# Writing out the layer loop and reading each layer's weights where they lie

**Profiler page.** How to read it: one execution, slowest core, us unless ns; L and a number is a source line. 1 busy time by engine, 2 the same in 40 slices (tenths; PEclk the granted TensorE clock), 3 DMA queues, 4 the chain that set the end, 5 groups by cost and what they waited for, 6 DMA issues and landing times.

```text
span 533.2 us, 11094 instructions
## 1 busy us (share of the span) xinstructions
PE 478.8 (90%) x3179; PEld 399.0 (75%) x3180; DVE 387.6 (73%) x1343; ACT 264.7 (50%) x565; POOL 262.9 (49%) x349
## 2 busy tenths in 40 slices
PE   6998889999999999996999999996999999999610
PEld 4886666667888898884898888884888888986410
DVE  4668888888777777774677777775577777786896
ACT  3823244444555555661556565661466555655630
POOL 4472388886454444441444443442345344434664
PEclk9999999999999999997999999998999999999665
DMA  9999411115111010111011010111011011113213
GB/s 255 235 114 260 131 35 36 36 36 92 51 57 43 34 57 31 56 59 35 22 45 56 31 61 32 55 61 40 6 56 61 32 56 37 55 37 104 65 39 119
DMA packets 48844, 36.30 MB, mean 68 GB/s; under 512 B 13960, under 2 KB 39888, under 8 KB 48784
## 3 DMA queue, kind: packets, MB, share of 16 engines
q1 hardware_dynamic: 45824, 29.73, 22.0%
q0 software_dynamic: 2432, 5.02, 2.9%
q10 hardware_dynamic: 528, 0.79, 0.4%
HBM read 14.85 MB, written 9.84 MB: 46 GB/s over the span
## 4 chain that ended last, share of the span: by engine, by line
PE 70%; POOL 10%; DVE 8%; issue 7%; DMA 2%; ACT 1%; SPq 0%; DVEq 0%; POOLq 0%
PE bank L1358 9%; PE bank L1284 7%; PE bank L1264 7%; POOL x_slots L550 6%; PE pair L1405 4%; PE pair L1387 4%; PE pair L1429 4%; PE bank L1442 4%; PE bank L1295 4%; PE bank L1296 4%; PE bank L1297 4%; PE pair L1383 4%; PE pair L1431 3%; PE bank L1322 3%; PE bank L1356 2%
## 5 line engine op out<-in xcount | busy, mean ns | idle before, releaser
L577 POOL TENSOR_TENSOR zhat<-zhat,lg_l 128x512 f32<-128x512 f32 x31 | 40.7, 1312 | 109.6 <-PE bank L1331 109.5
L1358 PE MATMUL bank<-f_l,G_sb 128*128 128x128 f32 x512 | 74.7, 279 | 0.0
L780 ACT ACTIVATE y_sb<-bank,gn_bi,gn_sc 128x512 f32<-128x512 f32 x32 | 24.9, 778 | 96.3 <-DVE gn_bi L1120 96.3
L1358 PEld LDWEIGHTS bank<-f_l,G_sb 128*128 128x128 f32 x512 | 69.1, 196 | 1.4 <-issue 1.4
L629 POOL DMA_INDIRECT y_rows<-yt,tile_ids x39 | 40.4, 1036 | 58.3 <-DVE yt L1166 44.8
L775 ACT ACTIVATE uT_h<-bank 128x512 fp32r<-128x512 f32 x32 | 19.1, 597 | 98.9 <-PE bank L1341 98.9
L1264 PEld LDWEIGHTS bank<-moe_w,h_T 128*128 128x128 f32 x312 | 39.7, 191 | 15.0 <-issue 15.0
L465 POOL TENSOR_TENSOR ln_rs<-ln_ve,half_neg 128x4 f32<-128x4 f32 x32 | 33.1, 1034 | 30.6 <-DVE ln_ve L804 30.4
L686 ACT ACTIVATE h_T<-bank,w_t 128x128 f32<-128x128 f32 x156 | 44.6, 375 | 4.8 <-PE bank L1284 4.8
L1284 PE MATMUL bank<-xtT,w_t 128*128 128x128 f32 x320 | 44.9, 283 | 0.2
L752 ACT ACTIVATE G_sb<-bank,par 128x512 f32<-128x512 f32 x64 | 42.7, 700 | 3.2 <-PE bank L1322 1.4
(11 more groups left out here) (196 smaller groups left out, 1241.9 us busy)
## 6 DMA issues: line engine op xcount, KB each, us to landing
w_t<-moe_w SPq DMA_DIRECT2D x41, 258.0 KB, 2.3
xt<-x_slots SPq DMA_DIRECT2D x41, 65.0 KB, 1.8
x_slots<-moe_w SPq DMA_DIRECT2D x1, 2644.5 KB, 21.8
x_sb<-in_L_attn_x SPq DMA_DIRECT2D x8, 256.0 KB, 6.0
moe_w<-in_L_ffn_w SPq DMA_DIRECT2D x1, 2048.0 KB, 19.9
moe_w<-y_rows SPq DMA_DIRECT2D x8, 256.0 KB, 5.2
out<-moe_w SPq DMA_DIRECT2D x8, 256.0 KB, 2.2
all_f<-in_L_attn_Wf SPq DMA_DIRECT2D x2, 512.0 KB, 4.5
```

The costliest lines, as they stand in the source:

```text
L1358: last = mm(bank[7][:, at_c], G_sb[:, k, at_c], f2_l[:, k, :], start=False, stop=k == 1)
```

**Old kernel.**

| | us |
|---|---|
| median of 3 runs | 535.2 (534.99 to 535.72) |
| profiled execution, span | 533.2 |
| TensorE matmuls busy | 478.8 (90%) |
| TensorE weight loads busy | 399.0 (75%) |
| VectorE busy | 387.6 (73%) |
| ScalarE busy | 264.7 (50%) |
| GpSimd busy | 262.9 (49%) |
| executed instructions | 11094 |

**Task.**

```python
def block(h, p):                       # scanned over L = 4 layers; x is (B=8, S=512, D=128), f32
    r = _retention(h, wk)              # causal (q k^T) v, each row over its clipped sum
    a, gate = split(r @ w1 + b1)
    m = _groupnorm1(a * silu(gate) @ w2 + b2, gg, gb)
    y = m + h
    f = gelu(y @ wf1 + bf1) @ wf2 + bf2
    return _layernorm(f + y, lg, lb)

xn = _layernorm(x)
s = scan(block, xn, params)
# 8 experts, top 1: each token goes through the expert with the highest router probability
g = silu(expert_w * (gelu(xn @ w1[e] + b1[e]) @ w2[e] + b2[e]))
out = x + s * g
```

**Change tried.** The `Fori` over layers becomes a Python loop on all five engines, so that `l` is an integer everywhere, every wait is for a constant and every slice of a layer is fixed; what is still found at run time is the number of a tile's expert. The working copies, the functions that fill them and their semaphores are gone; each reader takes its layer's part of the tensor that was loaded or made at the start. Where a working copy had waited for an input, the first reader now waits for it. `alone`, which raised a counter after some waits, becomes a plain wait.

```diff
-        m_l = sb("m_l", [P, D])
-        w_l = sb("w_l", [P, 2, 2 * D], f32r)
...
-        par = sb("par", [P, NPAR])
...
-        def alone(eng, s, v):
-
-
-            eng.wait_ge(s, v)
-            if not isinstance(v, int):
-                eng.sem_inc(passed, 1)
-
         def steps(eng, step, turns, width, lag):
 
-            for t in range(width):
-                step(0, t)
-            with eng.Fori(1, turns) as l:
+            for l in range(turns):
                 for t in range(width):
                     step(l, t)
             for t in range(lag):
...
+
+        PARTS = [("w", 0), ("f1", 0)] + [("w", l) for l in range(1, L)] + [("f1", l) for l in range(1, L)]
+
+        def parts_made(what, l):
+
+            return 2 * (PARTS.index((what, l)) + 1)
...
             def load_tile(j, k):
 
 
-                if not isinstance(j, int):
-                    alone(sp, pe_xt, j - TILE_LAG + 1)
+                need(sp, pe_xt, j - TILE_LAG + 1 if j >= TILE_LAG else 0)
...
-            with sp.Fori(1, L) as l:
+            for l in range(1, L):
                 for k in range(TURN_TILES):
                     load_tile((l - 1) * TURN_TILES + TILE_LAG + k, k)
...
-            def set_w(l):
-                need(pool, pe_a, l * B)
-                need(pool, th_done, l * B)
-                need(pool, gg_done, l * B)
-                need(pool, act_done, l * B)
-                pool.tensor_copy(par[:, GATE_B:VAL_B + 1], all_par[:, l, GATE_B:VAL_B + 1])
-                pool.tensor_copy(w_l[:, :, :], all_w[:, l, :, :]).then_inc(w_set, 1)
...
-                if not ends and t in (0, 1, 2, B - 1):
-                    if not (first and t == 1):
-                        {0: set_w, 1: set_f1, 2: set_ln, B - 1: set_m}[t](l)
...
-            with pool.Fori(1, L) as l:
+            for l in range(1, L):
                 for t in range(B):
                     step(l, t)
...
-                if t == (B - 2 if first else 1) and not ends:
-                    act.wait_ge(w_split, 1 if first else 2)
-                    act.activation(f1_parts_l[:, :, :], f1_parts[:, l, :, :], ACT.Copy).then_inc(f1_parts_set, 1)
...
                     if parted(l, t):
-                        parts_product(bank[3 + k], f1_parts_l, cols, y_h, y_l, pe_f1)
+                        parts_product(bank[3 + k], f1_parts[:, li], cols, y_h, y_l, pe_f1)
                     else:
-                        mm(bank[3 + k][:, :], f1_l[:, cols], y_sb[:, :], start=True, stop=True).then_inc(pe_f1, 1)
+                        mm(bank[3 + k][:, :], all_f1[:, li, cols], y_sb[:, :], start=True, stop=True).then_inc(pe_f1, 1)
...
-                    if b == 0:
-                        pe.wait_ge(m_set, w[2] + 1)
-                    mm(pair[:, 0, :], m_l[:, :], hT[:, b, :], start=True, stop=True).then_inc(pe_q, 1)
+                    mm(pair[:, 0, :], next_m[:, li, :], hT[:, b, :], start=True, stop=True).then_inc(pe_q, 1)
```

More of the change, by code:

```diff
@@ L210, in retention_moe_kernel @@
         scattered = sem("scattered")
-        m_set, w_set, w2_set = sem("m_set"), sem("w_set"), sem("w2_set")
-        f1_set, f2_set, ln_set = sem("f1_set"), sem("f2_set"), sem("ln_set")
         pe_S, pe_q, pe_A, pe_u, pe_uT = sem("pe_S"), sem("pe_q"), sem("pe_A"), sem("pe_u"), sem("pe_uT")
@@ L221, in retention_moe_kernel @@
         gn_done, y_done, G_done = sem("gn_done"), sem("y_done"), sem("G_done")
-        z_half, part_made, w_split = sem("z_half"), sem("part_made"), sem("w_split")
-        f1_parts_set, uT_split, y_high, y_split = sem("f1_parts_set"), sem("uT_split"), sem("y_high"), sem("y_split")
+        z_half, part_made = sem("z_half"), sem("part_made")
+        uT_split, y_high, y_split = sem("uT_split"), sem("y_high"), sem("y_split")
         z_done, hg_done, htok_done, hT_done = sem("z_done"), sem("hg_done"), sem("htok_done"), sem("hT_done")
@@ L234, in retention_moe_kernel @@
         e_s, e_last, dve_out, pool_out = sem("e_s"), sem("e_last"), sem("dve_out"), sem("pool_out")
-        out_done, passed = sem("out_done"), sem("passed")
+        out_done = sem("out_done")
         block = ctx.enter_context(nc.Block())
@@ L293, in turns_before @@
         def turns_before(l, t, place):
-            if isinstance(l, int) and l == 0:
+            if l == 0:
                 return sum(at < (t, place) for at in FIRST_TURNS)
@@ L302, in parted @@
         def parted(l, t):
-            return turn(l, t, EARLY) is not None and not (isinstance(l, int) and l == 0)
+            return turn(l, t, EARLY) is not None and not (l == 0)
         def parted_steps(l, t):
@@ L388, in _ @@
             sp.wait_ge(filled_out, 32)
-            sp.wait_ge(w_split, 1)
+            sp.wait_ge(part_made, parts_made("w", L - 1))
             sp.dma_start(moe_w2[:, :, :, :].rearrange("p e k d -> p (e k) d"),
@@ L472, in _ @@
                 pool.tensor_tensor(x_rs[:, of_b], x_ve[:, of_b], half_neg[:, :], ALU.pow).then_inc(x_rstd, 1)
-            def set_m(l):
-                need(pool, pe_q, (l + 1) * B)
-                pool.tensor_copy(m_l[:, :], next_m[:, l, :]).then_inc(m_set, 1)
-            def set_w(l):
-                need(pool, pe_a, l * B)
-                need(pool, th_done, l * B)
-                need(pool, gg_done, l * B)
-                need(pool, act_done, l * B)
-                pool.tensor_copy(par[:, GATE_B:VAL_B + 1], all_par[:, l, GATE_B:VAL_B + 1])
-                pool.tensor_copy(w_l[:, :, :], all_w[:, l, :, :]).then_inc(w_set, 1)
[L487 to L509, removed]
             pool.wait_ge(prod_done, L)
-            pool.tensor_copy(m_l[:, :], next_m[:, L - 1, :]).then_inc(m_set, 1)
             parts = [0]
@@ L530, in _ @@
             split_w(0)
-            pool.wait_ge(par_done, 1)
-            pool.wait_ge(w2_in, 16)
             pool.wait_ge(f1_in, 16)
-            pool.wait_ge(f2_in, 16)
             pool.wait_ge(ln_in, 32)
@@ L541, in scatter @@
             def scatter(l, t, place):
-                if not (isinstance(l, int) and l == 0 and t in SCATTERS):
+                if not (l == 0 and t in SCATTERS):
                     return
@@ L566, in step @@
             def step(l, t):
[L567 to L570, removed]
+                first = l == 0
+                ends = l == L
                 w = at(l, t, 3, B, LB)
-                if w and w[0] is not LB - 1:
-                    n, b, _ = w
-                    if b == 0:
-                        pool.wait_ge(ln_set, w[2] + 1)
+                if w and w[0] != LB - 1:
+                    n, b, li = w
                     pool.wait_ge(pe_zT, n + 1)
                     pool.tensor_tensor(zhat[:, b % 2, :, :], zhat[:, b % 2, :, :],
-                                       lg_l[:, :].unsqueeze(1).broadcast_to([P, C, D]), ALU.mult)\
+                                       all_lg[:, li, :].unsqueeze(1).broadcast_to([P, C, D]), ALU.mult)\
                         .then_inc(hg_done, 1)
@@ L581, in step @@
                     pool.tensor_tensor(htok[:, b * C:(b + 1) * C, 0:D], zhat[:, b % 2, :, :],
-                                       lb_l[:, :].unsqueeze(1).broadcast_to([P, C, D]), ALU.add)\
+                                       all_lb[:, li, :].unsqueeze(1).broadcast_to([P, C, D]), ALU.add)\
                         .then_inc(htok_done, 1)
@@ L602, in step @@
                     ln_pow(w[0], w[1])
-                if first and t == 1:
-                    set_f1(l)
                 if first and t == B - 1:
@@ L626, in tile_rows @@
                 pool.tensor_copy(tile_ids[q][:, :], slot_ids[:, bass.ds(j - TILE_LAG, 1)]).then_inc(ids_set, 1)
-                alone(pool, ids_set, j - TILE_LAG + 1)
-                alone(pool, yt_done, j - TILE_LAG + 1)
+                pool.wait_ge(ids_set, j - TILE_LAG + 1)
+                pool.wait_ge(yt_done, j - TILE_LAG + 1)
                 pool.indirect_dma_start(y_rows[:, :], bass.IndirectOffsetOnAxis(ap=tile_ids[q][:, :], axis=0),
@@ L647, in _ @@
                         split_w(l)
-                    pool.sem_inc(w_split, 1)
-                if t == B - 1:
-                    pool.sem_inc(w_split, 1)
             pool.wait_ge(ids_in, 16)
-            with pool.Fori(1, L) as l:
+            for l in range(1, L):
                 for t in range(B):
@@ L692, in gate @@
                 if w := at(l, t, 1, B, LB):
-                    act.wait_ge(pe_g, w[0] + 1)
-                    act.activation(th_sb[:, :], bank[3][:, :], ACT.Tanh, bias=par[:, GATE_B:GATE_B + 1],
+                    n, b, li = w
+                    if n == 0:
+                        act.wait_ge(par_done, 1)
+                    act.wait_ge(pe_g, n + 1)
+                    act.activation(th_sb[:, :], bank[3][:, :], ACT.Tanh, bias=all_par[:, li, GATE_B:GATE_B + 1],
                                    scale=0.5).then_inc(th_done, 1)
-                    act.activation(gg_sb[:, :], bank[3][:, :], ACT.Identity, bias=par[:, GATE_B:GATE_B + 1],
```

(90 more changed lines are left out.)

**Outcome.** Faster: a run takes 3.3% less time than it did.

| | before | after |
|---|---|---|
| median, us | 535.1 (534.67 to 535.72, 4 runs) | 517.47 (517.37 to 518.17, 4 runs) |
| span of the profiled execution, us | 533.2 | 515.4 |
| executed instructions | 11094 | 9900 |

The ratio is 0.967, with a 95% interval of 0.9652 to 0.9689: 17.6 us faster.

The account below looks back on a forecast made before the run. From the first loop pass on, TensorE was taken to set the time. 535.2 - 15.75 (passes) - 1.06 (gap at loop end) - 0.3 (layer 0 copy) = 518.1 us; predicted 518.0 us, range 510 to 524.

Parts of the forecast that it names:

- Passes without the jump take 114.3 us, 15.75 us less in all: Layer loop, TensorE: written out, passes two and three last as long as pass one, saving 7.61 + 8.14 us.
- the sum: Whole kernel: 15.75 us from the passes, 1.06 behind the loop and 0.3 in layer 0, taken from 535.2 us.
- The 1.06 us forecast behind the loop: At 487.05 us, where the loop ends: the gap called issue should go, saving 1.06 us.
- One gap of 3.1 to 3.5 us at the jump, and a slow clock for the rest of the excess: Heads of passes two and three: TensorE gaps of 3.14 and 3.52 us, then a stretch at granted clock 0.50.
- the imagined gaps in straight code: Inside written-out passes: six gaps of 3.14 us, each with 4.5 us of slow clock, would cost 46 us.
- Layer 0 gives 0.3 us, one copy behind a gap of GpSimd's own: Layer 0, GpSimd on the chain: one copy goes, saving 0.3 us; its 11.53 us gap at 49.73 us stays.
- The copies count for nothing: In the loop, weight and parameter copies go but none lies on the chain: 0 us counted.
- The longer code adds no traffic and doesn't run dry: Instruction queues, 0.54 and 0.22 MB: each pass seems loaded anew already, so written-out code adds no traffic.
- The rival time of 564 us: Straight code runs dry inside the passes, costing 46 us against 17 saved; chance of slower 0.03.
- Its milder form: Straight code: one gap of GpSimd's kind, 11.53 us, would still leave a gain; no separate chance given.

**Why the prediction of 518.0 us was right, and which steps missed.**

The forecast was 518.0 us, and 517.47 was measured. **The main cause is TensorE's own jump from the end of the loop's body back to its head**, taken twice. With the loop left on TensorE alone and written out on the other four engines, the kernel took 535.03 us, as much as before (535.38 beside it). With it written out on all five engines and the working copies kept, it took 519.02.

**Passes without the jump take 114.3 us, 15.75 us less in all: the mechanism held.** The lengths were read from pass one, which is entered without a jump back. After the change, passes two and three are 8.13 and 8.72 us shorter. Measured from the step before the jump to the step behind it, the two jumps cost 7.64 and 7.99 us, 15.63 together. The rest comes from steps elsewhere that became a little shorter; pass one too fell from 114.29 to 113.90 us. With the copies kept and the loop written out it was 113.84, so that this part belongs to the writing out.

**That 518.0 lies so near to 517.47 is in part luck.** Against the sum's 17.1 us, the span fell by 17.8. The 1.06 us forecast behind the loop were not there (that stretch became 0.09 longer). In their place came 1.10 more in passes two and three, 0.39 in pass one and 0.35 in layer 0, which the sum didn't have.

**One gap of 3.1 to 3.5 us at the jump, and a slow clock for the rest of the excess: wrongly divided.** The chain of waits of the kernel before shows two gaps at the jump:

```profile
364.62 3.52 issue
368.14 0.58 PE pair L1383 x3
368.72 1.76 issue
```

I counted only the first. At the two jumps the gaps are 5.05 and 5.28 us, and the slow clock is 2.59 and 2.71. The sum wasn't touched, as it went by whole passes. But the price of the imagined gaps in straight code used 4.5 us of slow clock for each, which is too much. That the clock is a matter of idling, not of jumping, was tried: with the loop written out and TensorE held for 3.21 us by a wait for a transfer, the granted clock fell to 0.50 as well, and 1.92 us were lost on top.

**The gap of 1.06 us behind the loop should go: missed, it was worth nothing.** The kernel before, in its chain of waits:

```profile
485.79 0.17 DVE gn_m L1009
...
487.05 1.06 issue
...
488.15 1.03 POOL ln_rs L465
```

From `gn_m` to GpSimd's `ln_rs` this takes 2.36 us, and in the kernel after it takes 2.36 us too (467.90 to 470.26). The gap was none of the loop's end. The view of waits of the kernel before has it as a wait for VectorE, which makes the input of `ln_rs`:

```profile
POOL ln_rs L465 <- DVE ln_ve L804: 1.1, 1, 1.1
```

VectorE has that input ready at 488.07 us before and at 470.19 after, 0.1 us ahead of `ln_rs` both times.

**Layer 0 gives 0.3 us, one copy behind a gap of GpSimd's own: too small, and not by that path.** It gave 0.65 us. The 11.53 us at 49.73 us are no gap of GpSimd's own but its wait for VectorE's `gn_ve`, and no copy lies between that wait and the scattering. Six copies run just before it; they take 1.4 us of GpSimd's time, in which it would otherwise have waited. What they cost is on VectorE, whose small operations beside them were slower (before, then after):

```profile
48.43 0.39 DVE L1117 TENSOR_TENSOR gn_d<-par,gn_m 128x1 f32<-128x1 f32 x1
...
48.31 0.15 DVE L1052 TENSOR_TENSOR gn_d<-all_par,gn_m 128x1 f32<-128x1 f32 x1
```

With the copies kept and the loop written out it took 0.39 us again. `gn_ve` then starts 0.44 us sooner in the kernel after (60.62 against 61.06 us), about 0.3 of them from here. The rest of the 0.65 isn't traced.

**The copies count for nothing: not settled as to size, and not quite so in layer 0 (above).** By the medians they are worth 1.5 us of the 17.6 (519.02 with them, 517.47 without), and in the traces pass one starts 0.90 us later with them (128.68 against 127.78) and the two later passes take 0.55 us longer each. The intervals of the ratios, 0.9659 to 0.971 and 0.9652 to 0.9689, overlap. Which copy holds up what inside the passes isn't shown.

**The longer code adds no traffic and doesn't run dry: held.** The queues that load instructions moved 0.62 MB instead of 0.76, for 9,900 executed instructions instead of 11,094. In the written-out passes, the view of waits shows no gap between TensorE's matmuls. The rival time of 564 us, from gaps inside the passes, had nothing behind it. Its milder form took 11.53 us for the size of one such gap on GpSimd; that was the wait for VectorE.

**Why the jump costs that much.** A taken jump as such is cheap: with short loops of one matmul in the written-out kernel, six jumps taken on TensorE, the time rose by 1.86 us, and the eight added matmuls alone make 1.78. The long jump goes back over a whole pass of 114 us. One queue of instruction loads made 33 wherever TensorE looped and 27 wherever it was written out, so these are TensorE's. With TensorE alone in a loop it made three from 238 to 250 us, against one with the loop written out: one of them started between 241 and 242 us, before the gap of 3.36 us, and one between 245 and 246, ahead of the gap of 1.36 us. So the runs point to instructions that have to be loaded again, once for each gap; that the engine waited for just these loads is argued from their times, not shown. The Trainium skill, "Runtime: NRT & Kernel Launch", Instruction fetch mechanics, states such a rule: "Branching breaks sequential prefetch", and a jump outside what is held waits for a load. By that rule the written-out kernel has no such wait and a short loop has none either, and both traces agree. The 16 KiB that this section of the Trainium skill gives for one block fit the 0.02 MB of one load here. Open is why a second load, and with it a second gap, comes after three matmul records. With 128 empty instructions ahead of the code, so that the head of the loop lay elsewhere, the kernel took 534.52 us, with gaps of 3.49 and 1.23 us three records apart as before.

**What to carry to other kernels.**

A loop whose body is long pays for each jump back, here 7.6 to 8.0 us beside passes of 114 us. The price is that of the busiest engine, behind which the others' gaps hide. Writing out the other four engines brought nothing (535.03 us against 535.38); writing out TensorE alone brought the time to 522.91, most of the way to the 519.02 of all five. Compare a pass that is entered without a jump back with one that isn't, step by step, and the price can be read off the trace before anything is changed. A piece called issue on the chain need not be a gap of that engine: two of those read here (1.06 and 11.53 us on GpSimd) were waits for VectorE, as the view of waits says, and the change took neither away.

**What the runs showed of the hardware.**

- TensorE and VectorE each have a gap of their own at a long jump back: 2.4 and 2.5 us on VectorE, against two on TensorE, of 3.1 to 3.5 and 1.2 to 1.9 us. VectorE's showed only once TensorE no longer jumped, and that kernel was 3.9 us slower than one with no jumps.
- TensorE idle for 3.21 us brought its granted clock from 1.00 to 0.50, and the time lost on top was 1.92 us; behind the two gaps of a jump, 5.05 us together, it was 2.59.
- The clock can also fall with no idle time of TensorE's in the record. In layer 0 of the kernel after, from 45 to 48 us, TensorE was busy for all 3.00 us at a granted clock of 0.65; the kernel before had 1.00 there. What brought it down isn't shown.
- While GpSimd copied small tensors, VectorE's subtraction of 128x1 elements took 0.39 us, in both kernels with the copies; without them it took 0.15.
